# Graph layer with experts: softmax weighting per item, scores spread in three bfloat16 parts, context and key sums in one product

## What was changed

The weighting is written as four products of 256 columns instead of one of 1024. The destination scores are split by VectorE into three bfloat16 parts that add up to the float, and the spread becomes three bfloat16 products into one PSUM sum, with a bfloat16 one-hot matrix. The raw scores now lie in the ring's room, so the first gather waits for the splitting. Context and key sum come from one product with a column of ones beside the values; the context is then turned by a transpose. The first three loads of expert weights wait until the last three groups of rows have landed.

```diff
-        s_dtab = buf(NT, R * H)
+        s_dtab = at(node.lo, NT, R * H)
+        s_parts = buf(NT, 3, R * H, dt=BF16)
-        ohT = buf(2, G // 2, P)
+        ohT = buf(2, G // 2, P, dt=BF16)
...
+            for n in range(NG - RING, NG):
+                sp.wait_ge(rows_in[n % RING], 16 * G * (n // RING + 1))
             sp.wait_ge(q_made, NT)
             for e in range(3):
                 load_w1(e)
...
+            pool.wait_ge(scores_split, 5)
             for n in range(NG):
...
+            def split_scores(c):
+                dve.wait_ge(stab_copied, 5 * c + 5)
+                raw, parts = s_dtab[:, 5 * c:5 * c + 5], s_parts[:, 5 * c:5 * c + 5]
+                for q in range(3):
+                    step(v.tensor_copy(parts[:, :, q], raw))
+                    step.settle()
+                    if q < 2:
+                        step(v.tensor_tensor(raw, raw, parts[:, :, q], ALU.subtract))
+                        step.settle()
+                dve.sem_inc(scores_split, 1)
...
-                part = ring[:, place(n, 4 * w):place(n, 4 * w) + 4, :].rearrange("p k (h d) -> p (k h) d", h=H)
-                v.tensor_tensor(part[:, :, 0:DH], part[:, :, 0:DH], part[:, :, DH:].broadcast_to([P, 4 * H, DH]), ALU.mult).then_inc(weighed, 1)
+                for k in range(4):
+                    item = ring[:, place(n, 4 * w + k), :].rearrange("p (h d) -> p h d", h=H)
+                    last = v.tensor_tensor(item[:, :, 0:DH], item[:, :, 0:DH], item[:, :, DH:].broadcast_to([P, H, DH]), ALU.mult)
+                last.then_inc(weighed, 1)
...
                 for k in range(G // 2):
-                    last = mm(psum[:, 4, k * R * H:(k + 1) * R * H], ohT[:, half, k],
-                              s_dtab[:, bass.ds(blocks[half * G // 2 + k], 1), :].rearrange("p a s -> p (a s)"))
+                    b = blocks[half * G // 2 + k]
+                    for q in range(3):
+                        last = mm(psum[:, 4, k * R * H:(k + 1) * R * H], ohT[:, half, k],
+                                  s_parts[:, bass.ds(b, 1), q, :].rearrange("p a s -> p (a s)"), q == 0, q == 2)
...
                     for a in range(KC):
-                        k_a, v_a = kv[0:rows_, a * P:(a + 1) * P], kv[0:rows_, D + a * P:D + (a + 1) * P]
-                        mm(psum[:, 5, a * P:(a + 1) * P], v_a, k_a, False, False, skip_group_check=True)
-                        last = mm(psum[:, 5, D + a:D + a + 1], k_a, ones[0:rows_, 0:1], False, False, skip_group_check=True)
+                        lo = a * (P + 2)
+                        last = mm(psum[:, 5, lo:lo + P + 1], kv[0:rows_, a * P:(a + 1) * P], values(kv)[0:rows_, a],
+                                  False, False, skip_group_check=True)
```

More of the change, by code:

```diff
@@ L179, in gps_layer @@
         wp_sb = buf(KC, D)
-        kv_sb = buf(2 * D)
+        kv_sb = buf(2 * D + KC)
         k_pos = buf(D)
-        ctxT = buf(KC, P)
+        ctx_sb = buf(KC, P)
+        ctxT = q_exp = buf(KC, P)
         k_sum = buf(KC, H)
         m_sb = buf(KC, D)
-        q_exp = buf(KC, P)
         q_pos = k_pos.rearrange("p (a n) -> p a n", a=KC)
+        qT_from = buf.lo
         qT = buf(2, KC, P)
+        buf(KC)
         qr = buf(KC, P)
-        kv_of = [kv_sb, qT.rearrange("p q a n -> p (q a n)")]
+        kv_of = [kv_sb, at(qT_from, 2 * D + KC)]
         pos_of = [k_pos, qr.rearrange("p a n -> p (a n)")]
@@ L194, in gps_layer, with values @@
         head_row = buf(D)
+        def values(kv):
+            return kv[:, D:].rearrange("p (a w) -> p a w", a=KC)
         tmp = Region(temps_from, temps_to)
@@ L317, in gps_layer @@
             sem, ("weighed", "oh_made", "sum_made", "sum_added", "slots_copied"))
-        kv_made, kv_taken, kv_ready, ctx_added, ctx_ready, m_made, m_copied = map(
-            sem, ("kv_made", "kv_taken", "kv_ready", "ctx_added", "ctx_ready", "m_made", "m_copied"))
+        kv_made, kv_taken, kv_ready, ctx_added, ctx_ready, ctxT_made, ctxT_copied, m_made, m_copied = map(
+            sem, ("kv_made", "kv_taken", "kv_ready", "ctx_added", "ctx_ready", "ctxT_made", "ctxT_copied", "m_made", "m_copied"))
+        scores_split = sem("scores_split")
         q_made, q_taken, q_ready, den_made, den_ready, invT_made, invT_copied = map(
@@ L774, in _ @@
             step(v.memset(minus[0:1], -1.0))
+            for kv in kv_of:
+                step(v.memset(values(kv)[:, :, P:], 1.0))
             step.settle()
             dve.sem_inc(lag_clear, 1)
+            def split_scores(c):
[8 more added lines that the diff above has]
+                dve.sem_inc(scores_split, 1)
             heads = "p (h k) -> p h k"
@@ L871, in mix_a @@
                 if beat == NT:
-                    dve.wait_ge(m_made, 1)
-                    v.tensor_copy(m_sb, psum[:, 7].rearrange("p (a o) -> p a o", a=KC)).then_inc(m_copied, 1)
+                    dve.wait_ge(ctxT_made, 1)
+                    v.tensor_copy(ctxT, psum[:, 7, 0:D].rearrange("p (a n) -> p a n", a=KC)).then_inc(ctxT_copied, 1)
                 t = beat - NT - 1
@@ L895, in mix_b @@
                     for a in range(KC):
-                        step(v.tensor_tensor(ctxT[:, a], psum[:, 5, a * P:(a + 1) * P], bdm[:], ALU.mult))
-                        step(v.tensor_scalar(k_sum[:, a], hmask[:, a], psum[:, 5, D + a:D + a + 1], None, ALU.mult))
+                        lo = a * (P + 2)
+                        step(v.tensor_tensor(ctx_sb[:, a], psum[:, 5, lo:lo + P], bdm[:], ALU.mult))
+                        step(v.tensor_scalar(k_sum[:, a], hmask[:, a], psum[:, 5, lo + P:lo + P + 1], None, ALU.mult))
                     step.settle()
                     dve.sem_inc(ctx_ready, 1)
+                if beat == NT:
+                    dve.wait_ge(m_made, 1)
+                    v.tensor_copy(m_sb, psum[:, 7].rearrange("p (a o) -> p a o", a=KC)).then_inc(m_copied, 1)
                 t = beat - NT - 1
@@ L903, in mix_b @@
                     v.tensor_tensor(x_sb[:, t - 2, :], x_sb[:, t - 2, :], psum[:, 7, D:], ALU.add).then_inc(mix_added, 1)
+            for c in range(4):
+                split_scores(c)
             one_hot(0, 0)
             one_hot(0, 1)
+            split_scores(4)
             pick(0, 0)
@@ L1307, in mix_a @@
                     a_.activation(kv[:, 0:D], psum[:, 7, 0:D], ACT.Exp)
-                    a_.copy(kv[:, D:], psum[:, 7, D:]).then_inc(kv_taken, 1)
+                    a_.copy(values(kv)[:, :, 0:P], psum[:, 7, D:].rearrange("p (a e) -> p a e", a=KC)).then_inc(kv_taken, 1)
                 t = beat - NT - 1
@@ L1524, in mix_a @@
                     for a in range(KC):
-                        last = mm(psum[:, 7, a * D:(a + 1) * D], ctxT[:, a], wp_sb[:, a])
-                    last.then_inc(m_made, 1)
+                        last = t_.transpose(psum[:, 7, a * P:(a + 1) * P], ctx_sb[:, a], ident)
+                    last.then_inc(ctxT_made, 1)
                 t = beat - NT - 1
@@ L1554, in mix_b @@
                     for a in range(KC):
-                        k_a, v_a = kv[0:rows_, a * P:(a + 1) * P], kv[0:rows_, D + a * P:D + (a + 1) * P]
-                        mm(psum[:, 5, a * P:(a + 1) * P], v_a, k_a, False, False, skip_group_check=True)
-                        last = mm(psum[:, 5, D + a:D + a + 1], k_a, ones[0:rows_, 0:1], False, False, skip_group_check=True)
+                        lo = a * (P + 2)
+                        last = mm(psum[:, 5, lo:lo + P + 1], kv[0:rows_, a * P:(a + 1) * P], values(kv)[0:rows_, a],
+                                  False, False, skip_group_check=True)
                     last.then_inc(ctx_added, 1)
+                if beat == NT:
+                    pe.wait_ge(ctxT_copied, 1)
+                    for a in range(KC):
+                        last = mm(psum[:, 7, a * D:(a + 1) * D], ctxT[:, a], wp_sb[:, a])
+                    last.then_inc(m_made, 1)
                 t = beat - NT - 1
@@ L1574, in _ @@
             pe.wait_ge(in_wt, 32)
-            pe.wait_ge(stab_copied, NT)
+            pe.wait_ge(scores_split, 5)
             mm(psum[:, 5, :], zrow[:, 0:P], zrow, True, False, skip_group_check=True)
```

## The computation

```python
# graph attention
h_src, h_dst = h_all[edge_type, src], h_all[edge_type, dst]
scores = einsum('ehd,hd->eh', h_src, attn_src) + einsum('ehd,hd->eh', h_dst, attn_dst)
scores = where(scores > 0, scores, 0.2 * scores)
amax = maximum(segment_max(scores, dst), 0.0)
w = exp(scores - amax[dst])
w = w / (segment_sum(w, dst) + 1e-12)[dst]
out = segment_sum(h_src * w[..., None], dst)
# linear attention
k_sum = k.sum(axis=2)                            # k, q = elu + 1
D_inv = 1 / maximum(einsum('bhnd,bhd->bhn', q, k_sum), 1e-6)
context = einsum('bhnd,bhne->bhde', k, v)
attn = einsum('bhnd,bhde->bhne', q, context) * D_inv
```

## Where the time went without the edit

| | |
|---|---|
| median of 3 runs | 1392.9 us (1385.52 to 1394.65) |
| profiled execution | 1395.49 us, span 1393.7 us |
| busy: PE / VectorE / ScalarE / GpSimd | 1259.8 / 718.4 / 595.9 / 590.6 us |
| gathers | from 227.25 us to 788.2 us |
| VectorE's wait for the rows of group 24, near the end of the loop | 9.32 us, to 771.75 us |
| granted TensorE clock, 500 to 700 / 700 to 850 us | 0.98 / 0.85 |

### Its profile

How to read it: one execution, slowest core, us unless ns; L and a number is a source line. 1 busy time by engine, 2 the same in 40 slices (tenths; PEclk the granted TensorE clock), 3 DMA queues, 4 the chain that set the end, 5 groups by cost and what they waited for, 6 DMA issues and landing times.

```text
span 1393.7 us, 23169 instructions
## 1 busy us (share of the span) xinstructions
PE 1259.8 (90%) x7070; PEld 994.2 (71%) x7071; DVE 718.4 (52%) x1684; ACT 595.9 (43%) x1551; POOL 590.6 (42%) x538
## 2 busy tenths in 40 slices
PE   8999999899999899999998746792999999999996
PEld 6444444577776677777776526792999999999995
DVE  5831101478778778778887667601333333333331
ACT  2333332266666565656666444500333333333331
POOL 0000005777777777777777400265122222222222
PEclk9999998899999999999999875555999999999998
DMA  6323444444544444444455339222122222222221
GB/s 235 156 125 137 152 190 155 132 128 131 137 133 132 136 129 128 130 125 133 130 140 167 117 121 360 98 88 90 23 38 38 35 37 34 38 38 36 36 35 23
DMA packets 69720, 154.96 MB, mean 111 GB/s; under 512 B 14845, under 2 KB 41845, under 8 KB 64143
## 3 DMA queue, kind: packets, MB, share of 16 engines
q0 software_dynamic: 30816, 70.11, 21.3%
q1 hardware_dynamic: 38832, 83.92, 17.0%
HBM read 108.03 MB, written 45.95 MB: 110 GB/s over the span
## 4 chain that ended last, share of the span: by engine, by line
PE 47%; POOL 33%; issue 11%; DVE 4%; DMA 3%; ACT 1%; SPq 1%; DVEq 0%; ACTq 0%; POOLq 0%
PE psum L1408 45%; POOL arena L550 29%; POOL expert_rows L565 2%; POOL expert_rows L560 2%; PE psum L1630 1%; PE psum L1670 1%; DMA expert_rows<-arena 1%; DMA arena<-node_rows,idx_i 1%; DMA group_first<-arena 1%; DVE arena L988 1%; DVE arena L984 1%; PE psum L1416 0%; DMA node_rows<-arena 0%; DMA arena<-in_x 0%; DVE arena L855 0%
## 5 line engine op out<-in xcount | busy, mean ns | idle before, releaser
L1408 PE MATMUL psum<-arena 128*128 128x128 f32 (+7 forms) x6411 | 1195.9, 337 | 41.6 <-DVE arena L855 21.9
L1408 PEld LDWEIGHTS psum<-arena 128*128 128x128 f32 (+1 forms) x6411 | 924.6, 197 | 270.4 <-issue 177.9
L550 POOL DMA_INDIRECT arena<-node_rows,idx_i x416 | 434.5, 1045 | 138.3 <-issue 126.1
L574 POOL DMA_INDIRECT out<-arena x56 | 97.7, 1745 | 323.4 <-DVE arena L1210 285.0
L1391 ACT ACTIVATE arena<-psum,arena 128x128 f32<-128x128 f32 x448 | 126.7, 372 | 197.8 <-PE psum L1408 197.7
L1298 ACT COPY arena<-psum 128x792 f32 x104 | 85.2, 819 | 153.8 <-PE psum L1408 153.7
L1207 DVE TENSOR_TENSOR arena<-psum,arena 128x256 f32<-128x256 f32 x56 | 23.8, 425 | 220.4 <-PE psum L1408 220.4
L1292 ACT ACTIVATE arena<-iota_r,ndl 128x128 f32<-128x128 f32 x416 | 132.3, 394 | 0.8 <-issue 0.8
L845 DVE TENSOR_TENSOR arena<-arena 128x1024 f32<-128x1024 f32 x104 | 126.5, 1216 | 2.0 <-ACT arena L1361 2.0
L1257 ACT COPY arena<-psum 128x512 f32<-128x512 f32 x100 | 58.4, 588 | 116.7 <-PE psum L1408 116.7
L1199 DVE TENSOR_SCALAR arena<-arena 128x1024 f32 x112 | 79.7, 754 | 44.6 <-PE psum L1408 26.6
(11 more groups left out here) (232 smaller groups left out, 714.0 us busy)
## 6 DMA issues: line engine op xcount, KB each, us to landing
node_rows<-arena SPq DMA_DIRECT2D x24, 1056.0 KB, 3.9
arena<-in_w SPq DMA_DIRECT2D x16, 1024.0 KB, 9.6
arena<-local_destinations SPq DMA_DIRECT2D x52, 256.0 KB, 3.3
arena<-expert_rows SPq DMA_DIRECT2D x56, 130.0 KB, 2.1
arena<-node_rows,idx_i POOLq DMA_INDIRECT x416
arena<-item_runs SPq DMA_DIRECT2D x26, 128.0 KB
out<-arena SPq DMA_DIRECT2D x1, 3072.0 KB
arena<-in_x SPq DMA_DIRECT2D x4, 640.0 KB, 15.0
```

What stands on the lines that cost most here:

```text
L550: g.indirect_dma_start(out=ring[:, place(n, k), :], out_offset=None, in_=h_tab, in_offset=bass.IndirectOffsetOnAxis(ap=idx_i[:, i:i + 1], ...
L574: g.indirect_dma_start(out=out, out_offset=bass.IndirectOffsetOnAxis(ap=tok_u[:, par:par + 1], axis=0), in_=y_out[:, par], in_offset=None, ...
L1408: return t_.matmul(o, lhsT, rhs, start=first, stop=last, **kw)
```

## Timing with the edit

New time over old: 0.9932, so faster.

The new kernel takes 1381.45 us (median of 12 runs, 1379.53 to 1385.12) against 1390.99 us of the kernel before in the same runs (1384.88 to 1396.41): a ratio of 0.9932, 95% interval 0.9911 to 0.9952. It is 9.5 us faster where 23 us were forecast, less than half of the gain; the time itself lies in the upper part of the stated range.

What follows compares the result with a forecast made beforehand. The prediction took GpSimd's row gathers to bound the loop; 21 us from less gather stretch and about 2 us from held-back expert weights gave 1393 - 23 = 1370 us, 8 in 10 within 1353 to 1385.

Steps and rivals of the forecast that it cites:

- VectorE does 0.3 us more per product, in its slack: At VectorE's weighting product, cut into four: 0.3 us more VectorE work per product, taken to fit in its slack.
- GpSimd sets the pace: In the loop where the change acts: 416 row gathers set the pace, floor 520 us against 561 us seen.
- the gathers' gain: At gathers blocked by VectorE: stretch per group of 16 falls from 1.6 to 0.8 us, saving 21 us.
- the cheaper spread: On TensorE: two passes of 281 ns per item become three short ones and two sums merge; buys little.
- The splitting of the scores: Before the loop: splitting the scores is hidden before the first gather; no cost was put on it.
- the held-back expert weights: At the last wait for rows: holding back the expert weights removes most of it, about 2 us.
- The named way to lose: TensorE idles before each group, its clock falls, the TensorE-VectorE chain paces over 22 us a group: about 1410 us; slower 0.05.

## Looking back

### Why the prediction found the gain of the gathers and missed what it costs

- **The main cause.** The time fell by 9.5 us because writing the weighting as four products, one per item, took the delay of the gathers off the path, and it fell no further because the same edit, and to a lesser part the rest of the change, made the chain of TensorE, VectorE and ScalarE longer. With the weighting alone put into the kernel before, it took 1383.6 us against 1391.9. Leaving out every second gather takes the gathers off the path and shows the two sides. The kernel before fell by 27.6 us to 1364.4 us, the one with the weighting by item by 5.2 us to 1378.4 us: so the edit removed 22.4 us of the gathers' delay and lengthened the chain by 14.0 us. The 8.3 us of the weighting alone are the difference of the two by construction; the runs split that gain and do not check it a second time. In the new kernel the chain alone takes 1380.8 us, 16.4 us more than the old one, and the whole kernel 1381.45 us. The forecast of 1370 us lay above the old chain's 1364.4 us and below the new one's.

- **Where the 16.4 us are.** Not in the middle of the loop: there a group (16 gathers) takes 20.97 us in the new kernel with half of the gathers, against 21.38 us in the old one. The last three groups take 66.5 us against 53.4 us, and what follows the start of the last group 4.0 us more. There the granted clock of TensorE was lower as well (0.83 against 1.00 from 700 to 780 us). Why the last groups lengthen so much is open.

- **Wrong, and the step that failed: "VectorE does 0.3 us more per product, in its slack".** The size was fair (1.42 us for four products, 1.22 us for one), the slack was not there. VectorE is only 54% busy over the span, but TensorE stands waiting at the start of a group's sums: with half of the gathers its weight loads waited 1.06 us for the weighting instead of 0.85 us. That adds 0.20 us to each group in the middle of the loop, 3.7 us over the 18 groups of steady period. The rest of the 14.0 us comes mainly in the last three groups (4.1 us) and after them, where TensorE also ran at half clock for part of the time; from 700 to 780 us the clock was 1.00 in the old kernel with half of the gathers and 0.96 with the weighting by item.

- **Wrong in part: "GpSimd sets the pace".** It did, but the chain stood right behind it. VectorE waited for rows before groups 7 to 17 (18.5 us) and before group 24 (9.32 us); groups 19 to 22 took the same 21.38 us in the kernel before with all its gathers and with half of them. The sum counted the gathers' gain in full and asked nowhere what the chain would take without them. The new kernel with half of its gathers takes the same 1380.8 us, so a faster GpSimd can give it nothing measurable more.

- **Right in size, but not free: the cheaper spread.** The prediction said that it buys little. TensorE's spread went from 104.1 to 91.3 us busy. With the weighting by item and the held-back weights but the float spread the kernel took 1383.4 us, with the bfloat16 spread and the merged sums 1381.45 us, a difference within the spread of the runs. The group's period fell from 21.58 to 20.97 us in the middle of the loop, and the start, groups 10 and 11, the end of the loop and the work after it gave that back in the two traces. Where the gathers are off the path, the change without its weighting made the kernel 6.8 us slower (1364.4 to 1371.2 us), which the prediction did not see. The splitting of the scores was hidden, as it said: the first gather starts at 227.50 us instead of 227.25 us.

- **Wrong, by little: the held-back expert weights.** They were put at 2 us. Added to the weighting by item they changed nothing (1383.61 and 1383.37 us), though the recorded wait for rows fell from 6.7 to 3.1 us.

- **The named way to lose came in part.** The prediction feared that TensorE, with less work, would idle before each group and lose its clock, and that groups would then take over 22 us each. In the middle of the loop that did not come: the clock was 1.00 from 500 to 700 us. Near the end the new kernel's clock was 0.50 for about 10 us (748 to 758 us), and with half of the gathers its last three groups took 22.2 us each. But the clock also fell with the float spread and the weighting by item (0.50 from 755 to 765 us), so the lighter spread isn't its only cause. Eight products added in each of the last groups did not hold the clock up. The Trainium skill, "TensorE: Matmul & The Clock Gate", Part 1, says that the clock follows how busy the engine has been. The granted clock here fell near the end of the loop, where TensorE also waits, but the old kernel with half of the gathers waits there too (12.7 of 15 us busy from 745 to 760 us) and kept 1.00, so what decides was not isolated. What the dips cost the whole kernel stays open; a run of eleven product records of a group's sums took 4.26 us at 0.50 and 2.37 us at 1.00.

### What to carry to other kernels

A producer that paces a loop may have the next chain a few per cent behind it (here 22.1 us a group with the gathers, 21.4 us without their delay). So the worth of freeing it is found by taking it away altogether (here half of the gathers: 27.6 us), and the price of the cure by putting the cure into that same stripped kernel (here 14.0 us). An engine that is half idle over the span has no slack at the place where another engine waits for it; look for that wait before longer work is called free. Compare such kernels stretch by stretch: here the middle of the loop got quicker and its end slower. Cut only those instructions that the blocked engine meets, and weigh the cut's own time against the wait behind it.

### What the runs showed of the hardware

- A GpSimd row gather of 128 rows that starts inside VectorE's product of two SBUF operands is held until the running instruction ends, and gets in between two VectorE instructions that follow each other directly. With only the product cut, the gathers that start inside it fell from 1.21 us in the mean (1.91 at most, products of 1.22 us) to 1.07 us (1.18 at most, products of about 0.4 us), and the mean of all from 1045 to 1011 ns. An undisturbed gather took 0.95 us. The one-hot comparison, which has one large SBUF operand, held a gather too: 1.19 us.
- Eleven product records of a group's sums, alike in form, took 2.37 us at a granted clock of 1.00 and 4.26 us at 0.50.
- The last three groups were the slower, the lower the granted clock from 700 to 780 us: 53.4 us at 1.00, 57.5 us at 0.96, 61.7 us at 0.91, 66.5 us at 0.83, in four kernels with half of the gathers and no wait for rows. The four differ in the weighting and in the rest of the change as well, so which is cause and which is effect is not shown.
